# A decoder megakernel on one core: the first attention's setup done by quads, its maxima split by GpSimd, its one-head queries made by ScalarE

### Which function is being tuned?

```python
# x, ctx: (32, 128, 128)
x = x + tanh(g_xattn[0]) * L0_xattn(layernorm(x), ctx, ctx, wq, bq, wk, bk, wv, bv, wo, bo)

def L0_xattn(q, k, v, ...):                     # 16 heads of 8
    qh = (q @ wq.T + bq).reshape(b, 16, l, 8)   # a plain reshape: "head" h is rows 8h..8h+7
    kh = (k @ wk.T + bk).reshape(b, 16, l, 8)
    vh = (v @ wv.T + bv).reshape(b, 16, l, 8)
    score = einsum('bhij,bhjk->bhik', qh, kh.reshape(b, 16, 8, l)) / sqrt(8)
    out = einsum('bhls,bhsd->bhld', softmax(score), vh).reshape(b, l, 128)
    return out @ wo.T + bo
# then the first feed-forward, and three more pairs; the third feed-forward is a mixture of
# eight experts, the fourth attention has a mask, the fourth feed-forward butterflies
```

### Which lines change?

The setup goes by quads, with its steps woven into the first iterations of the first attention (`project(t + PROJECT)`), which now begin at t = -11. Each of four chunks of x and context has a signal of its own, and GpSimd makes the norms of a chunk as its statistics come. ScalarE normalises x, TensorE reads the context where it lies, and a transposed quad is copied in one instruction. Stores of queries and values are by quads. The weights of later layers are loaded by SyncE in its iteration t = 1, and four transposes of weights and masks move to the start of the mixture of experts. In the first attention GpSimd now splits the maxima, as it did in the last, and ScalarE makes all four one-head queries of a quad instead of two.

```diff
-        stage_q = shared[:, :].rearrange("p (b d) -> p b d", d=P)
+        stage_q = late[:, :].rearrange("p (b d) -> p b d", d=P)
...
-        STATS_BEFORE = {"L0": 1, "L2": 5, "L3": 7}
+        SPLIT_BY_POOL = ("L0", "L3")
+        PROJECT = 10
         def iterations(layer):
-            return range(-X_LEAD, NT + (R_ROW - QT + 1 if layer == "L2" else ATT[layer]["lag"]))
+            return range(-1 - PROJECT if layer == "L0" else -X_LEAD, NT + (...))
...
 # SyncE: four weights of this layer first, then x and context by turns
+                             A["x"][b].rearrange(tok)).then_inc(S(f"chunk_in{c}"), 16)
                 sp.dma_start(context[:, 1024 * c:1024 * c + 1024].rearrange("p (b d) -> p b d", d=P),
-                             A["ctx_1024"][b].rearrange(tok)).then_inc(S("ctx_in"), 16)
+                             A["ctx_1024"][b].rearrange(tok)).then_inc(S(f"ctx_in_o_back{c}"), 16)
+            def later_weights():            # 20 loads that ScalarE's queue issued before
+                for n in range(2):
+                    sp.wait_ge(S(f"q_out_slot_in{n}"), 16 * NQ // 2)
+                ...
 # SyncE, in iteration t of the first attention
                     c = quad(t, 8)
                     if c is not None:
                         past(sp, "t_xt", c)
+                        sp.wait_ge(S(f"q_out_slot_in{c % 2}"), 16 * (c // 2 + 1))
                         sp.dma_start(xn_quad[...], q_scratch[QT * c:QT * c + QT]...)
...
+                    c = t + PROJECT
+                    if live(c, NQ):
+                        for n, (scratch, stage, name) in enumerate(...):
+                            sp.wait_ge(S("a_qv"), 2 * c + n + 1)
+                            past(sp, f"{name}{c % 2}", 16 * (c // 2))
+                            sp.dma_start(scratch[rows]..., stage[:, rows, :]).then_inc(S(f"{name}{c % 2}"), 16)
+                    if t == 1:
+                        later_weights()
-            for c in range(4):
-                sp.wait_ge(S("a_qv"), 2 * 8 * (c + 1))
-                ...
-            sp.wait_ge(S("l0a_stored"), 32 * 4)
 # GpSimd
-            each_tile(pool, keep_ctxT, lead=2)
+            for c in range(4):
+                pool.wait_ge(S("stats"), 2 * QT * (c + 1))
+                norm_of(2 * QT * c, 2 * QT)             # ten small instructions in series
+                pool.sem_inc(S("a_norm"), 1)
             pool.wait_ge(S("bo"), 1)
-            pool.wait_ge(S("a_xn"), NT)
+            pool.wait_ge(S("a_xn"), NQ)
             pool.tensor_tensor(x[...], x[...], over_blocks(bo_row[:, :], NT), ALU.add).then_inc(S("x_bo"), 1)
...
+            for v in range(NT):
+                split_maxima(0, v)                      # wait t_mx; copy, subtract, copy, subtract
 # ScalarE
+            def project(c):
+                n = c + 1
+                if live(n, NQ):
+                    act.wait_ge(S("a_norm"), n // 2 + 1)
+                    past(act, "a_xt", n - 1)
+                    for j in range(QT):
+                        u = QT * n + j
+                        m = act.activation(xn_ahead[:, n % 2, j, :], tile_of(x, u), ACT.Identity,
+                                           bias=shift[:, u:u + 1], scale=rstd[:, u:u + 1])
+                    m.then_inc(S("a_xn"), 1)
+                if live(c, NQ):
+                    act.wait_ge(S("a_xt"), c + 1)
+                    past(act, "a_qp", 2 * (c - 1))
+                    act.activation(xnT_ahead[:, c % 2, :], bank[c % 2], ACT.Copy).then_inc(S("a_xe"), 1)
...
-                    if layer == BUTTERFLY and quad(t, 2) is not None:
+                    if layer in SPLIT_BY_POOL and quad(t, 2) is not None:
                         one_head_queries(quad(t, 2), 0)
 # TensorE (the per-tile l0a and the weights' transposes go from here)
+            def project(c):
+                n = c + 1
+                if live(n, NQ):
+                    ...
+                    for j in range(QT):
+                        pe.transpose(bank[n % 2][:, j * P:(j + 1) * P], xn_ahead[:, n % 2, j, :], ident[:, :])
+                    for j in range(QT):
+                        m = pe.transpose(bank[2 + n % 2][...], tile_of(context, QT * n + j), ident[:, :])
+                    m.then_inc(S("a_xt"), 1)
+                if live(c, NQ):
+                    pe.wait_ge(S("a_xe"), c + 1)
+                    pe.wait_ge(S("a_ctxT"), c + 1)
+                    past(pe, "a_qv", 2 * c)
+                    for j in range(QT):
+                        m = pe.matmul(bank[4][...], xnT_ahead[:, c % 2, j * P:(j + 1) * P], l0_T[:, 0, :], ...)
+                    m.then_inc(S("a_qp"), 1)
+                    for j in range(QT):
+                        m = pe.matmul(bank[7][...], tile_of(contextT, QT * c + j), l0_T[:, 2, :], ...)
+                    m.then_inc(S("a_qp"), 1)
...
+                    if not own and t == 0:
+                        pe.wait_ge(S("a_qv"), 2 * NQ)
                     pair_of_scores(t, 0, t + 2, 1)
...
+                    if not own:
+                        project(t + PROJECT)
 # VectorE
+            def project(c):
+                n = c + 1
+                if c in (0, 2, 4):
+                    chunk_stats(c // 2 + 1)
+                if live(n, NQ):
+                    dve.wait_ge(S("a_xt"), n + 1)
+                    dve.tensor_copy(contextT[:, QT * P * n:QT * P * (n + 1)], bank[2 + n % 2]).then_inc(S("a_ctxT"), 1)
+                if live(c, NQ):
+                    for n, (stage, own_bank, bias) in enumerate(((stage_q, bank[4], bq_row), (stage_v, bank[7], bv_row))):
+                        dve.wait_ge(S("a_qp"), 2 * c + n + 1)
+                        dve.tensor_tensor(stage[:, QT * c:QT * c + QT, :], own_bank..., over_blocks(bias[:, :], QT),
+                                          ALU.add).then_inc(S("a_qv"), 1)
...
-                    parts = live(v) and layer != BUTTERFLY
+                    parts = live(v) and layer not in SPLIT_BY_POOL
 # the transposes of con_nat, moe_b1n and mask_f, and their copies out, move to the experts' start
```

More of the change, by code:

```diff
@@ L200, in gated_layers @@
         quad_m = late[:, at + 328:at + 332]
-        twice_mean, spread = (late[:, at + 332 + 4 * i:at + 336 + 4 * i] for i in range(2))
         at += 344
@@ L206, in gated_layers @@
         starts_0 = sb("starts_0", [P, NE])
-        minus_half = sb("minus_half", [P, QT])
+        minus_half = sb("minus_half", [P, 2 * QT])
+        twice_mean = sb("twice_mean", [P, 2 * QT])
+        spread = sb("spread", [P, 2 * QT])
         expert_no = sb("expert_no", [P, NE])
@@ L339, in _ @@
             tok = "b s d -> s b d"
+            for i, name in enumerate(("L0_xattn_wq", "L0_xattn_wk", "L0_xattn_wv", "L0_xattn_wo")):
+                sp.dma_start(l0_nat[:, i, :], A[name]).then_inc(S("w_l0"), 16)
             for c in range(4):
@@ new lines, in row @@
+            def row(name):
+                return A[name].unsqueeze(0).broadcast_to([P, A[name].shape[0]])
+            def later_weights():
+                for n in range(2):
+                    sp.wait_ge(S(f"q_out_slot_in{n}"), 16 * NQ // 2)
+                sp.dma_start(quant_src[:, 0, :].rearrange("p (c d) -> p c d", d=P),
+                             A["L0_ffn_w1"].rearrange("(c p) d -> p c d", p=P)).then_inc(S("w_f0"), 16)
+                sp.dma_start(quant_src[:, 2, :], A["L0_ffn_w2"]).then_inc(S("w_f0"), 16)
+                sp.dma_start(l2_wq[:, :], A["L2_xattn_w_q"]).then_inc(S("w_att"), 16)
+                for i in range(2):
+                    sp.dma_start(l2_wkv[:, i, :].rearrange("p (h d) -> p h d", d=DH),
+                                 A["L2_xattn_w_kv"][:, i * DH:(i + 1) * DH].unsqueeze(1).broadcast_to([P, NH, DH])
+                                 ).then_inc(S("w_att"), 16)
+                sp.dma_start(l2_wo[:, :], A["L2_xattn_w_concat"]).then_inc(S("w_att"), 16)
+                sp.dma_start(l3_wq[:, :], A["L3_xattn_WQ"]).then_inc(S("w_att"), 16)
+                sp.dma_start(l3_wkv[:, 0, :], A["L3_xattn_WK"]).then_inc(S("w_att"), 16)
+                sp.dma_start(l3_wkv[:, 1, :], A["L3_xattn_WV"]).then_inc(S("w_att"), 16)
+                sp.dma_start(l3_wo[:, :], A["L3_xattn_WO"]).then_inc(S("w_att"), 16)
+                sp.dma_start(switch_w[:, :], A["L2_ffn_switch_w"]).then_inc(S("w_moe"), 16)
+                sp.dma_start(switch_b[:, :], row("L2_ffn_switch_b")).then_inc(S("w_moe"), 16)
+                sp.dma_start(moe_b1n[:, :], A["L2_ffn_b1"].rearrange("e (c p) -> (e c) p", p=P)).then_inc(S("w_moe"), 16)
+                sp.dma_start(moe_b2_rows[:, :], A["L2_ffn_b2"].rearrange("e d -> (e d)").unsqueeze(0)
+                             .broadcast_to([P, NE * P])).then_inc(S("w_moe"), 16)
+                sp.dma_start(con_bias[:, 0, :], row("L3_ffn_b_con")).then_inc(S("w_con"), 16)
+                sp.dma_start(con_bias[:, 1, :], row("L3_ffn_down_bias")).then_inc(S("w_con"), 16)
```

(183 more changed lines are left out.)

109 lines of the change are left out of this document (26 added, 83 removed).

### What does the profiler show before the change?

How to read it: one execution, slowest core, us unless ns; L and a number is a source line. 1 busy time by engine, 2 the same in 40 slices (tenths; PEclk the granted TensorE clock), 3 DMA queues, 4 the chain that set the end, 5 groups by cost and what they waited for, 6 DMA issues and landing times.

```text
span 1236.7 us, 28955 instructions
## 1 busy us (share of the span) xinstructions
PE 951.2 (77%) x9306; PEld 559.0 (45%) x9306; DVE 829.1 (67%) x2434; ACT 672.1 (54%) x1449; POOL 305.9 (25%) x556
## 2 busy tenths in 40 slices
PE   0747998988475646657999998279936999999799
PEld 0532444444244523332455554157722455544498
DVE  3744777885798989983788887345572466667444
ACT  0213555553576546654777765045524677776366
POOL 2140000000000000000033354624412788867100
PEclk9975999999566976765999999689965799999799
DMA  9246456632999810000000000012231001111011
GB/s 213 68 100 33 36 42 48 48 35 31 249 180 178 120 68 1 1 1 1 2 2 11 11 19 11 22 47 61 57 83 34 36 36 54 53 54 53 2 32 36
DMA packets 285149, 67.00 MB, mean 54 GB/s; under 512 B 206113, under 2 KB 277857, under 8 KB 285026
## 3 DMA queue, kind: packets, MB, share of 16 engines
q1 hardware_dynamic: 271968, 48.40, 25.9%
q0 software_dynamic: 4896, 14.18, 3.4%
q10 hardware_dynamic: 8162, 2.80, 1.0%
HBM read 34.80 MB, written 30.56 MB: 53 GB/s over the span
## 4 chain that ended last, share of the span: by engine, by line
PE 56%; DVE 26%; issue 6%; ACT 4%; DMA 3%; ACTq 2%; POOL 1%; DVEq 1%; SPq 0%; POOLq 0%
PE bank L985 16%; DVE nmax L1399 7%; PE bank L1013 6%; PE bank L1079 3%; PE bank L1239 3%; PE bank L997 3%; PE bank L1224 3%; PE bank L988 3%; DVE small L1571 3%; PE bank L1269 2%; PE bank L1277 2%; DVE q_one L1563 2%; PE bank L975 2%; DVE q_one L1600 2%; PE bank L1084 2%
## 5 line engine op out<-in xcount | busy, mean ns | idle before, releaser
L1399 DVE TENSOR_REDUCE nmax<-bank 128x8 f32<-128x1024 f32 x192 | 234.4, 1221 | 170.7 <-PE bank L988 170.3
L703 ACT ACTIVATE probs_space<-bank 128x1024 f32<-128x1024 f32 x192 | 196.5, 1024 | 162.7 <-PE bank L997 161.9
L985 PE MATMUL bank<-q_one,k_all 32*128 32x512 f32 x768 | 226.7, 660 | 34.3 <-DVE nmax L1399 28.9
L988 PE MATMUL bank<-k_one,q_all 32*128 32x512 f32 x768 | 237.3, 694 | 6.9 <-ACT k_one L711 4.7
L580 POOL TENSOR_TENSOR var_b<-stats 128x4 f32<-128x4 f32 x8 | 1.7, 209 | 551.8 <-DVE stats L1306 551.7
L1013 PEld LDWEIGHTS bank<-probs_space,vals 128*32 128x32 f32 x3072 | 74.2, 111 | 127.4 <-issue 126.8
L1013 PE MATMUL bank<-probs_space,vals 128*32 128x128 f32 x3072 | 127.6, 285 | 0.0
L985 PEld LDWEIGHTS bank<-q_one,k_all 32*128 32x128 f32 x768 | 64.1, 192 | 65.8 <-issue 62.0
L711 ACT ACTIVATE k_one<-k_all,one_head 128x512 f32<-128x512 f32 x96 | 68.8, 721 | 29.4 <-DVE k_all L1419 27.9
L997 PE MATMUL bank<-nmax_one,ones_bf 12*128 12x512 bf16 x384 | 80.5, 392 | 0.0
L988 PEld LDWEIGHTS bank<-k_one,q_all 32*128 32x128 f32 x768 | 63.8, 200 | 13.0 <-issue 7.7
(11 more groups left out here) (280 smaller groups left out, 2221.2 us busy)
## 6 DMA issues: line engine op xcount, KB each, us to landing
expert_rows<-zeros SPq DMA_DIRECT2D x8, 2128.5 KB, 32.9
late<-in_L_ffn_up_weights_dram POOLq DMA_DIRECT2D x9, 512.0 KB, 3.9
late<-_L_ffn_down_weights_dram POOLq DMA_DIRECT2D x9, 512.0 KB, 4.0
q_one<-expert_rows SPq DMA_DIRECT2D x40, 64.5 KB
x<-in_x_dram SPq DMA_DIRECT2D x4, 512.0 KB, 13.5
context<-in_ctx_dram SPq DMA_DIRECT2D x4, 512.0 KB, 9.9
q_scratch<-k_one SPq DMA_DIRECT2D x4, 512.0 KB, 3.3
v_scratch<-moe_w SPq DMA_DIRECT2D x4, 512.0 KB, 4.6
```

Of the source, the lines that this page charges most:

```text
L703: act.activation(probs[:, 2 * g:2 * g + 2, :, :].rearrange("k g i q -> k (g i q)"), bank_pair[1][:, :, :].rearrange("k g f -> k (g f)"), A ...
L985: pe.matmul(bank[2 + s], group(k_all, u, 2 * g + s), group(q_one, u, 2 * g + s), start=not masked, stop=False)
L988: m = pe.matmul(bank[s], group(q_all, v, 2 * f + s), group(k_one, v, 2 * f + s), start=not masked, stop=True)
L1399: dve.tensor_reduce(nmax[:, u % 2, 0, :].rearrange("q (g i) -> q g i", i=HG)[:, 2 * g:2 * g + 2, :], bank_pair[0][:, :, :].rearrange("q g ...
```

### How long did it take before?

| what | value |
|---|---|
| median of 3 runs (lowest, highest) | 1242.13 us (1238.74, 1242.86) |
| profiled execution: its time, its span | 1238.53 us, 1236.7 us |
| busy: TensorE, VectorE, ScalarE, GpSimd | 951.2, 829.1, 672.1, 305.9 us |
| first score matmul of the first attention | 97.05 us from the span's start |
| last reduction of maxima in the first attention starts | 289.5 us |

### What was predicted before the run?

Bound up to 97 us by a serial chain of load, setup, store and reload, then in attention by exchanging scores and maxima. 42 + 5 + 8 - 4 = 51 us gained: 1191 us, range 1172 to 1210.

### Faster or slower?

Faster: a run takes 2.4% less time than it did.

The changed kernel took 1211.64 us, the median of four runs (1206.97 to 1214.46), against 1242.2 us for the kernel before (four runs): a ratio of 0.9756, 95% interval 0.9714 to 0.9797. The profiled execution took 1214.33 us, its span is 1212.6 us, 24.1 us under the 1236.7 us of before; it is one of the two slower runs of the four, and the profiled execution of before (1238.53 us) is faster than all of its timed runs, so the traces show 6.5 us less than the 30.6 us between the medians.

A forecast was written before the change was run, and what follows sets the result against it.

The forecast's parts named there:

- the main term: Setup ahead of the first attention: overlapping load, setup loop, store and reload brings the first scores 42 us earlier.
- The step that failed: Setup before the first attention: first scores at about 55 us instead of 97.05, TensorE's setup work staying near 33 us.
- The start: Beginning of the setup: it can start when the first chunk is in, at about 14 us.
- The gain in the attention: Attention loop: VectorE loses small instructions and copies between reductions, halving the wait for maxima, 8 us.
- The slower end that the prediction named: Attention: GpSimd's split late, 32 tiles wait 1.5 us more (48 us), reloads leave 40 us gain: about 1250 us; slower 4%.
- The clock at the start of the attention: First scores: TensorE comes from work instead of a pause, so part of 25 us at clock 0.50 goes, 5 us.
- The costs: Bias added to all of x holds GpSimd at the first maxima; moved loads and transposes cost a little: 4 us.

### Why was the prediction wrong?

It forecast 1191 us, a gain of 51 us; measured were 1211.64 us, a gain of 30.6 us (24.1 us between the two profiled executions). The direction was right, the main term came to about half of what was said.

**The main cause of the gain** is that the first attention's scores start 22.6 us sooner, at 74.5 instead of 97.05 us. In the trace that is the sum of two parts. The setup's first transposes come 18.7 us sooner, at 19.3 and not at 38 us, since they wait for a quarter of x instead of all x, the statistics of 32 tiles and later layers' weights. With all x awaited and all statistics taken first in the changed kernel they came at 29.55 us, so 10.2 us belong to x and its statistics; the other 8.4 us, for the weights and the norms, no run takes apart. From there to the first scores it took 55.1 us, against 59.1 us before, 4.0 us less. In these 55.1 us store, reload and the attention's first steps run beside the setup: with all of the setup put ahead of the attention again, a pause of 15.3 us came back, the first scores slipped by 9.1 us to 83.6 us and the kernel took 1222.8 us. But the setup itself got slower, which took much of that back.

**The step that failed** is "I put the first scores at about 55 us, 42 us earlier". It took the setup's length from TensorE's 33 us of work, as if TensorE would be fed. In fact each of the last three chunks of x went through a serial round of 13.5 us: statistics 1.6 us, ten GpSimd instructions 4.2 us, normalising 1.7 us, TensorE's transposes and projections 5.2 us, a VectorE addition 0.7 us, and only then the next chunk's statistics, because VectorE's program has them behind the addition. TensorE was busy 35.9 of 55.4 us, at a mean clock of 0.75: four times it idled 4.2 to 5.4 us and went on at half clock. With the statistics taken two to four quads (groups of four tiles) ahead instead of one, and nothing else changed, the first scores came at 59.4 us and the time was 1193.65 us. That this is so near the forecast is in part luck: the first scores account for 15.1 us, and the attention was 6.4 us shorter in that trace, as its clock fell less. With all x awaited and all statistics taken first, the setup started 10.2 us later and the first scores still came 8.1 us sooner than in the changed kernel (1198.9 us): the rounds cost more than the early start brings. The start was mis-sized as well, 14 us forecast and 19.3 measured: the first chunk's statistics, norm and normalising stand between its arrival at 11.3 us and the first transposes.

The Trainium skill says in "Perfetto Trace Analysis", DMA Optimizations, that splitting a transfer into smaller chunks may let some of it start sooner. No run here shows that: x came in four transfers of 512 KB before and after, and what the change split is the wait for them.

After a wait of 5.44 us four transposes took 1.11 us, the time of the lower of TensorE's two clock levels (1.2 GHz), and 0.60 us after 5 us of work, at the upper (2.4 GHz). The Trainium skill says in "Perfetto Trace Analysis", Matmul Optimizations, that matmuls should run back to back because TensorE's power follows its use. The trace agrees as far as speed tells, with 1.11 us after the wait and 0.60 us after work.

**The gain in the attention** was forecast at 8 us, half of the score matmuls' wait for the maxima, because VectorE would lose its small instructions. With the split and the queries given back to VectorE the kernel took 1213.1 us, no measurable difference; the attention's length moved by 0.4 us. Those instructions lay where VectorE waits for TensorE: without them VectorE idled 29.0 us ahead of its reductions in 150 us, with them 22.0. The slower end that the prediction named, GpSimd's split coming too late for TensorE, did not show either: giving the split back won nothing. About half of the wait that remains, 12.1 us in 150 us, is due to another instruction, the 0.67 us addition that makes a quad's keys just ahead of a reduction. With the keys copied by ScalarE, their bias left out, the once-a-quad wait fell from 1.50 to 0.40 us, all such waits to 6.0 us in 150 us, the attention took 12.4 us less and the kernel 1195.7 us. About half of the 12.4 us goes with TensorE's clock, which did not fall in that run: with the statistics further ahead and the keys still on VectorE, the attention took 204.8 us, against 198.8 with the keys on ScalarE and 211.2 in the changed kernel.

**The clock at the start of the attention** was to give 5 us. From the first scores to the transposes of the third reloaded quad it took 31.6 us after and 32.5 us before: 0.9 us. TensorE did come to the scores at the upper level, and the first four score matmuls took 1.13 us instead of 2.10; but after waits of 0.83 and 1.41 us for reductions of maxima the third lot, at 79.6 us, took 2.08 us. The granted clock was 0.67 and then 0.52 over the first 32 us, so coming from work instead of a pause did not keep it up; no run here tells why.

**The costs** were forecast at 4 us. Between the traces 1.5 us were lost behind the attention, less than two executions of one kernel differ by here, and the addition of the bias to x on GpSimd held nothing: it ended at 75.2 us, before the first maxima were whole at about 79.4.

### What carries over to other kernels?

When a loop is woven so that each engine has a step of it, write down the order of each engine's program and follow one item round: a producer that stands behind the consumer of the item before makes the loop a serial round, whatever the busy times say. An early start is worth only as much as the stages behind it can take up; read the stage's length from the longest round of dependences, not from the busiest engine. And before moving work off an engine, see whether it lies ahead of what others wait for or inside that engine's own waiting.

### What did the hardware show?

GpSimd's power took 1.64 to 1.69 us on 128 x 8 numbers, where the other nine instructions of the norm took 0.20 to 0.21 us each: 39% of the norm's 4.2 us.

In the first attention the same wait of 1.50 us, once a quad, was followed by a fall of TensorE's clock in three quads in a row of the changed kernel (0.93 over 24 us, quads of 24.1 us). With the statistics further ahead, and with all x awaited, none of four quads in a row showed a fall (1.00, 22.6 us each). The runs don't show what makes the difference.
